# FFN row transposes on VectorE, silu on ScalarE and down products in six PSUM banks, in a gated attention and FFN block

**Profiler page.** One profiled execution on the slowest core, in us unless ns is written; L12 is line 12 of the kernel. 1 busy time (PEld: TensorE's weight loads), 2 busy tenths in 40 slices (PEclk: granted clock), 3 DMA queues, 4 the chain that ended last, 5 costly groups with the idle time before them and its releaser, 6 DMA issues.

```text
span 871.0 us, 12870 instructions
## 1 busy us (share of the span) xinstructions
PE 855.0 (98%) x4087; PEld 706.8 (81%) x4087; DVE 653.3 (75%) x1081; ACT 461.1 (53%) x1130; POOL 403.1 (46%) x344
## 2 busy tenths in 40 slices
PE   8999999999999999999999999999999999999997
PEld 6678888888888887888888888888888888888876
DVE  5988877777786878679688478788487887587882
ACT  5787575756666757546056265165363364461550
POOL 4664555555565665437144444155253256151250
PEclk9999999999999999999999999999999999999999
DMA  9233847272728131567333256043275143243202
GB/s 329 78 107 121 270 153 253 84 241 85 242 97 277 48 133 38 212 234 266 116 120 135 97 187 248 14 165 122 74 247 187 48 164 107 96 171 117 90 38 98
DMA packets 60406, 128.73 MB, mean 148 GB/s; under 512 B 7616, under 2 KB 20416, under 8 KB 60352
## 3 DMA queue, kind: packets, MB, share of 16 engines
q1 hardware_dynamic: 58960, 125.95, 41.9%
q10 hardware_dynamic: 1392, 2.10, 0.7%
HBM read 99.93 MB, written 27.79 MB: 147 GB/s over the span
## 4 chain that ended last, share of the span: by engine, by line
PE 86%; DVE 6%; ACT 3%; issue 1%; DMA 1%; POOL 1%; ACTq 0%; DVEq 0%
PE psum L1880 34%; PE psum L1591 20%; PE psum L1930 18%; PE psum L1660 9%; PE psum L1616 4%; DMA xs<-x_t 1%; PE psum L1704 1%; ACT e L800 1%; POOL hT L705 1%; DVE bn L1055 1%; DVE K L1149 1%; DVE mx L1105 1%; DVE e L1097 0%; DVE qT L1079 0%; DVE mx L1094 0%
## 5 line engine op out<-in xcount | busy, mean ns | idle before, releaser
L1880 PE MATMUL psum<-xv,ring 128*128 128x512 f32 x1344 | 308.0, 390 | 1.0 <-ACT a L985 0.7
L1880 PEld LDWEIGHTS psum<-xv,ring 128*128 128x128 f32 x1344 | 251.3, 188 | 55.1 <-ACT a L985 1.1
L705 POOL TENSOR_TENSOR hT<-th,hT 128x512 fp32r<-128x512 f32 x48 | 86.7, 1806 | 200.7 <-ACT hT L1005 200.7
L1930 PE MATMUL psum<-w_d,hT 128*128 128x512 f32 x768 | 177.7, 390 | 1.3 <-POOL hT L705 0.8
L1930 PEld LDWEIGHTS psum<-w_d,hT 128*128 128x128 f32 x768 | 143.6, 188 | 32.7 <-POOL hT L705 2.0
L554 POOL TENSOR_TENSOR e<-e,rden 128x616 f32<-128x616 f32 x64 | 78.0, 1219 | 110.4 <-DVE rden L1131 75.2
L800 ACT ACTIVATE e<-psum,nmx,q_scale 128x77 f32<-128x77 f32 x256 | 102.9, 428 | 3.1 <-DVE nmx L1111 3.1
L973 ACT ACTIVATE a<-psum 128x512 f32<-128x512 f32 x48 | 28.7, 599 | 131.6 <-PE psum L1880 131.4
L1471 DVE SCALAR_TENSOR_TENSOR acc<-psum,gate_ffn,acc 128x512 f32<-128x512 f32 x64 | 47.6, 749 | 65.1 <-PE psum L1930 65.1
L1660 PE MATMUL psum<-wo,aT 128*128 128x512 f32 x384 | 95.5, 398 | 0.5 <-DVE aT L1079 0.5
L1591 PE MATMUL psum<-xT,wq 128*128 128x512 f32 x360 | 89.1, 398 | 0.4 <-DVE qT L1079 0.4
(11 more groups left out here) (110 smaller groups left out, 1204.7 us busy)
## 6 DMA issues: line engine op xcount, KB each, us to landing
ring<-w_var SPq DMA_DIRECT2D x48, 896.0 KB, 4.6
w_var<-stage SPq DMA_DIRECT2D x12, 896.0 KB, 4.6
x_ln<-x SPq DMA_DIRECT2D x32, 256.0 KB, 4.7
x_res<-x SPq DMA_DIRECT2D x32, 256.0 KB, 5.2
x_mid<-x_res SPq DMA_DIRECT2D x32, 256.0 KB, 2.0
x<-x_mid SPq DMA_DIRECT2D x16, 512.0 KB, 5.6
acc<-x_mid SPq DMA_DIRECT2D x16, 512.0 KB, 6.2
out<-acc SPq DMA_DIRECT2D x32, 256.0 KB, 2.0
```

The costliest lines, as they stand in the source:

```text
L705: nc.gpsimd.tensor_tensor(hT[:, 1, i % HH, j, :], h[:, :], hT[:, 0, i % HH, j, :].bitcast(f32), ALU.subtract).then_inc(h_lo, 1)
L1880: last = nc.tensor.matmul(psum[:, bank, :], stat, mov, start=start and j == 0, stop=j == len(terms) - 1, skip_group_check=not start)
L1930: last = nc.tensor.matmul(m_bank[t % 2][:, :], hT[:, a, m, t // TT, (t % TT) * P:(t % TT + 1) * P], w_d[:, HH * h + m, :], start=m == 0 an ...
```

**Old kernel.**

- median of 3 runs: 872.28 us (872.03 to 872.45)
- the profiled execution: 872.86 us
- its span: 871.0 us
- PE busy: 855.0 us (98%)
- DVE busy: 653.3 us (75%)
- ACT busy: 461.1 us (53%)
- POOL busy: 403.1 us (46%)
- granted TensorE clock: full speed in all 40 slices
- chain that ended last: PE 86%, DVE 6%, ACT 3%, POOL 1%, DMA 1%

**Task.**

```
x = x + tanh(g_xattn) * xattn(layernorm(x), ctx, ctx, Wq, Wk, Wv, Wo)   # 2 x 2048 rows of 512, 16 heads, 77 keys
n = layernorm(x)                                                       # no weight, no bias
gate = n @ (w_gate / 127).T                                            # int32 weights, 1536 x 512
up   = n @ (w_up / 127).T
h    = silu(gate) * up
x = x + tanh(g_ffn) * (h @ (w_down / 127).T)
```

**Modification.** For the second to fourth pair the rows are normalised by GpSimd instead of VectorE, and are then transposed by VectorE in blocks of 32 x 32, from SBUF to SBUF (`x2_t0`, `x2_t1`), in 32 instructions per pair that are spread over the slots of the pair before (`turns`, `FILL`). The row operands are formed from these tiles instead of from PSUM, and the low parts of the sums stand in the place of `x2`. The first pair keeps TensorE's transposes. ScalarE computes silu itself instead of tanh, so the two multiplications of VectorE behind it go away, and the factor 0.5 in `gate_ffn` with them. In the second half of a pair, down products of tiles 2 to 5 go to banks of the gate and up products, and the last three slots of tiles 0 to 2 are held back and mixed with `p4` and `p3` of the last slot. The statistics of the next pair's rows, their loads and the search for the largest weight stand elsewhere. The tile `causal` lies over another, and gaps keep `ring` at the same place as `xv` modulo 256 bytes.

```diff
-            b12 = sb("b12", [P, KH, TB], f32, b2)
-            sb("gap2", [P, 2 * G * GK + 2 * NV * P - PT * D - KH * TB], f32, b2)
+            x2_t1 = sb("x2_t1", [P, KD, TB], f32, b2)
+            sb("gap2", [P, ALIGN], f32, b2)
             ring = sb("ring", [P, 3, 7, KH, P], f32r, b2)
+            x2_t0 = sb("x2_t0", [P, KD, TB], f32, b2)
...
+        def down_bank(h, t):
+
+            bank = {2: set_c[0], 3: set_b[1], 4: set_c[1], 5: set_a[1]}
+            return psum[:, bank[t], :] if h and t in bank else m_bank[t % 2][:, :]
...
# GpSimd, pair(p)
+                    if p + 1 < NP and m in (2, HH - 1):
+                        rstd_ahead(2 * p + 2 + m // 3)
+                        mean_ahead(2 * p + 2 + m // 3)
+                    if p + 1 < NP and m in (2, 3):
+                        normalise(2 * p + 2, range(2 * m - 4, 2 * m - 2))
                     if p + 1 < NP and m == HH - 1:
-                        rstd_ahead(2 * p + 2)
-                        rstd_ahead(2 * p + 3)
+                        normalise(2 * p + 3)
                 if p + 1 < NP:
-                    variants_low(p + 1)
+                    for j in LO_ORDER:
+                        xv_low(p + 1, j, j)
...
# ScalarE
-                nc.scalar.activation(th1[:, :], psum[:, set_a[i % 2], :], ACT.Tanh, scale=0.5 * W_SCALE)\
-                    .then_inc(tanh1_done, 1)
+                nc.scalar.activation(th1[:, :], psum[:, set_a[i % 2], :], ACT.Silu, scale=W_SCALE)\
+                    .then_inc(silu1_done, 1)
...
                 if more:
-                    xv_copy(p + 1, B11, b11_at)
-                tanh2(last)
-                tanh1(last)
+                    xv_round(p + 1, B11)
+                silu2(last)
+                silu1(last)
                 if more:
-                    b12_copy(p + 1)
+                    xv_high(p + 1, T1)
                 h_high(last, 0)
+                if more:
+                    xv_round(p + 1, B21)
                 h_high(last, 1)
                 if more:
-                    xv_high(p + 1, T1)
-                    xv_copy(p + 1, B21, b21_at)
+                    xv_high(p + 1, T3)
                     xv_high(p + 1, T2)
-                    xv_high(p + 1, T3)
                     xv_high(p + 1, T4)
-                    b22_copy(p + 1)
+                    xv_round(p + 1, B22)
...
# VectorE
+            def turn_rows(q, half_of, ops):
+
+                tiles = slice(TT * half_of, TT * half_of + TT)
+                dve.wait_ge(x2_normed, PT * q + TT * (half_of + 1))
+                if q > 1:
+                    dve.wait_ge(xb_lo, nth(XB_ORDER, q - 1, B22))
+                for op in ops:
+                    a, c = divmod(op, HG)
+                    rows = x2[a * HD:(a + 1) * HD, tiles, :].rearrange("p t (k n) -> p t k n", n=P)
+                    to = x2_t[half_of][c * HD:(c + 1) * HD].rearrange("p k (t n) -> p t k n", n=P)
+                    nc.vector.transpose(to[:, :, :, a * HD:(a + 1) * HD], rows[:, :, :, c * HD:(c + 1) * HD])\
+                        .then_inc(x2_turned, 1)
...
-            def silu2(i):
-
-                dve.wait_ge(tanh2_done, i + 1)
-                nc.vector.scalar_tensor_tensor(th2[:, :], th2[:, :], 1.0, c22[:, :], ALU.add, ALU.mult)\
-                    .then_inc(silu2_done, 1)
-
-            def silu1(i):
-
-                dve.wait_ge(tanh1_done, i + 1)
-                nc.vector.scalar_tensor_tensor(th1[:, :], th1[:, :], 1.0, psum[:, set_a[i % 2], :],
-                                               ALU.add, ALU.mult).then_inc(silu1_done, 1)
...
+            FILL = (3, 5, 7, 10, 12, 15, 17, 20, 23)
+
             def first_half(p, more):
                 for t in range(PT):
-                    if more:
-                        stats2(2 * p + 2 + t // TT, t % TT)
-                    elif t < HH:
+                    if not more and t < HH:
                         dve.wait_ge(rd_used, HH)
                         largest(MH + t, w_d[:, 2 * t:2 * t + 2, :].bitcast(f32).rearrange("p m d -> p (m d)"))
                     result(p, 0, t)
-                    if more and t >= PT - 2:
-                        normalise2(2 * p + 2, range(2 * (t - PT + 2), 2 * (t - PT + 2) + 2))
-                if more:
-                    normalise2(2 * p + 3)
+                    if more:
+                        turns(p + 1, range(FILL[t], FILL[t + 1]))
...
-                        silu2(i - 1)
-                        silu1(i - 1)
                         hidden1(i - 1)
                         upper2(i - 1)
                         hidden2(i - 1)
-                    if p == 0 and m < HH or p == NP - 1 and m >= HH:
+                    if p == NP - 1:
                         largest_gu(i)
+                    if more and 1 <= m <= TT:
+                        for t in (2 * m - 2, 2 * m - 1):
+                            stats2(2 * p + 2 + t // TT, t % TT)
+                    if more and m == HH:
+                        turns(p + 1, range(FILL[0]))
+                    if more and HH < m < HH + 4:
+                        at = (23, 26, 29, 32)[m - HH - 1:m - HH + 1]
+                        turns(p + 1, range(at[0], at[1]))
+                    if more and m == MH - 2:
+                        form(p + 1, T1)
+                    if more and m == MH - 1:
+                        form(p + 1, T3)
...
# TensorE, end of pair(p)
-                if more:
-                    turn(p + 1, B11)
-                    turn(p + 1, B12)
+                early, late = range(HH - 2), range(HH - 2, HH - 1)
+                down(p, 1, 0, early)
                 p4(last)
+                down(p, 1, 1, early)
                 p3(last)
-                down(p, 1, 0, range(HH - 1))
-                down(p, 1, 1, range(HH - 1))
+                down(p, 1, 2, early)
+                for t in range(3):
+                    down(p, 1, t, late)
...
-                down(p, 1, 0, range(HH - 1, HH))
-                down(p, 1, 1, range(HH - 1, HH))
-                if more:
-                    turn(p + 1, B22)
-                    turn(p + 1, B21)
-                for t in range(2, PT):
+                for t in range(3):
+                    down(p, 1, t, range(HH - 1, HH))
+                for t in range(3, PT):
                     down(p, 1, t)
```

More of the change, by code:

```diff
@@ L69, in flamingo_gated_block @@
     FIRST = (2, 3, 0, 1)
+    ALIGN = 32
     PT = 2 * TT
@@ L184, in flamingo_gated_block @@
             wide_h = sb("wide_h", [P, MH, P], f32, b3)
[L185 removed]
+        sb("region_b", [P, 2 * H * SK + 2 * NV * P + PT * D + 2 * KD * TB + 21 * KH * P + 2 * ALIGN])
         with ExitStack() as c0:
@@ L190, in flamingo_gated_block @@
             avg = sb("avg", [P, P], f32, c0)
+            causal = sb("causal", [P, HG, SK], f32, c0)
         with ExitStack() as c1:
@@ L214, in flamingo_gated_block @@
         v_full = (v_first, v_late)
+        x2_t = (x2_t0, x2_t1)
+        formed_rows = x2[:, :, :].rearrange("p (v k) n -> p v k n", v=TT)
+        b11, b21 = x2_t0[:, 0:KH, :], x2_t0[:, KH:KD, :]
+        b12, b22 = x2_t1[:, 0:KH, :], x2_t1[:, KH:KD, :]
         psum = ctx.enter_context(nc.psum_tensor("psum", [P, 8, 512], f32))
@@ L272, in flamingo_gated_block @@
         var2_eps, rstd2_ready = sem("var2_eps"), sem("rstd2_ready")
-        x2_normed0, x2_normed, nmean_ready = sem("x2_normed0"), sem("x2_normed"), sem("nmean_ready")
+        x2_normed, nmean_ready = sem("x2_normed"), sem("nmean_ready")
+        x2_turned = sem("x2_turned")
         p1_full, p2_full, p3_full, p4_full, p5_full, p6_full, p7_full = (sem(f"p{i}_full") for i in range(1, 8))
@@ L330, in xv_low_ready, with formed, variant, rounded @@
                 eng.wait_ge(xv_lo, nth(LO_ORDER, q, j))
-        def xv_parts(j):
-            return xv[:, j, 0], xv[:, j, 1], xy[:, j, 1]
+        def formed(q, j):
+            return nth((T1, T3, T2, T4) if q else FORMED, q, j)
+        def variant(q, j):
+            return formed_rows[:, FORMED.index(j)] if q else xy[:, j, 1]
+        def rounded(q, j):
+            return nth((B11, T1, B21, T3, T2, T4, B22) if q else HI_ORDER, q, j)
+        def last_use(j):
+            return {B11: p1_full, B21: p2_full, T4: p4_full, T1: p5_full, T2: p6_full, T3: p7_full, B22: p3_full}[j]
         def pair_of(bank):
             return psum[:, bank:bank + 2, :]
+        TURNS = HG * HG
+        def turned(half, q):
+            return TURNS * (2 * (q - 1) + half + 1)
+        def down_bank(h, t):
+            bank = {2: set_c[0], 3: set_b[1], 4: set_c[1], 5: set_a[1]}
+            return psum[:, bank[t], :] if h and t in bank else m_bank[t % 2][:, :]
         block = ctx.enter_context(nc.Block())
@@ L386, in load_w, with residual @@
                     .then_inc(w_in[i % 3], 16)
-            def residual(n, first=False, ahead=False, keeps=((), ())):
+            def residual(n, first=False, ahead=False, keeps=((), ()), rows_ahead=False):
                 for t in range(TT):
@@ L393, in residual @@
```

(209 more changed lines are left out.)

19 lines of the change are left out of this document (6 added, 13 removed).

**Outcome.** New time over old: 0.9847, so faster.

The changed kernel takes 859.15 us (858.76 to 859.32, 4 runs) against 872.37 us of the kernel before on the same chip (872.03 to 872.48, 4 runs): ratio 0.9847, 95% interval 0.9836 to 0.9859, 13.2 us less.

A forecast was written before the change was run, and what follows sets the result against it. TensorE was taken to bound the kernel in the FFN stage. Crossings (12.2 us) and the last pair's end (up to 2.17 us) sum to 14.3 us, giving 857.9 us; with 1 us for GpSimd, 858.8 us was predicted, range 855 to 865.

The forecast's parts named there:

- The transposes: On TensorE, 32 transposes of the next pair's rows at each of three crossings are removed; sixteen take 1.75 us.
- Transposes and waits of a crossing, 4.06 us: At each crossing from pair to pair, 11.32 us hold products of 7.26 us; the other 4.06 us go, 12.2 us over three.
- the detour over ScalarE, VectorE and GpSimd: At a crossing, the chain leaves TensorE at 592.29 us and returns to an even stream of products at 603.61 us: 11.32 us.
- The wait at the end of the last pair: Last pair's end, 9.43 us around 32 products: six banks and the new order should free up to 2.17 us.
- VectorE's transposes fit: In the first half, 20 transposes and eight accumulations take VectorE 19 us, within about 21.8 us of TensorE work.
- The strongest way to the other side: A VectorE transpose costs 1.3 us, the first half needs 32 us, TensorE waits 10 us in three pairs: about 889 us.
- The new waits: GpSimd, normalising beside its low parts, may fall behind by one or two us in single slots; 1 us added.
- The relief of VectorE: VectorE loses its two silu products in each slot, 0.68 and 1.18 us.

**Why the prediction was right, and what it left out.**

The predicted time was 858.8 us, the measured 859.15 us. The main cause is that TensorE, which bounds the FFN stage, no longer transposes the next pair's rows and no longer waits at the pair ends. In the profiled executions the FFN products, from the first to the last, took 494.27 us before and take 481.58 us now, 12.7 of the 13.6 us by which the span became shorter, at an unchanged rate of 0.227 us each.

- The transposes. The forecast took 96 transposes at 0.109 us from the chain. With 96 unread transposes added to the changed kernel, it took 10.9 us more, 870.02 us. This shows their price, and that TensorE is the bound where they stand.
- Transposes and waits of a crossing, 4.06 us. The 104 products around the crossing from the second to the third pair took 27.69 us and take 23.62 us, 4.07 us less. Of that 3.5 us are the transposes (32 x 0.109), and 0.55 us the wait behind the detour over ScalarE, VectorE and GpSimd: with nothing changed in the old kernel but silu on ScalarE, the detour left the chain and the crossing took 10.77 us instead of 11.32.
- The wait at the end of the last pair, of which "up to 2.17 us" were to be freed. That pair went from 122.33 to 120.04 us, 2.29 us. With two banks and the old order put back, the stretch around 32 products at its end took 9.42 us again, against 9.43 us in the kernel before.
- VectorE's transposes fit. They were put at 0.65 us and take 0.702 us: 20 of them and the 8 accumulations make 20 x 0.702 + 8 x 0.746 = 20.0 us in the 21.8 us of the first half's down products. The strongest way to the other side, transposes of 1.3 us each, did not come.
- The new waits were put at 1 us, for GpSimd. GpSimd is in the chain in the first pair alone, for 0.43 us. The larger part was not forecast: in each of the first three pairs three of VectorE's transposes stand ahead of a sum that TensorE needs, right behind the first half, and the 140 products there take 32.19 us instead of 31.75, 0.44 us each time. Together the waits are 1.75 us.
- The relief of VectorE was put at its two silu products, 0.68 and 1.18 us per slot. About 0.38 us of it came back: the product that makes the hidden values (`c<-c,th`) went from 0.69 to 1.07 us on average (the last section). The fit above holds even so.
- That the sum came out so close is partly luck. The ends of the pairs gave 14.5 us (14.3 in the forecast), the new waits took 0.75 us more than the forecast had for them, and the part of the span outside the four pairs became 0.9 us shorter (0.58 us ahead of them, 0.3 us behind), which the forecast did not have. No cause of that was sought. The forecast's own terms, taken from 872.28 us, give 858.9 and not 858.8 us.

What the forecast did not say is how much the parts need each other. It counted silu on ScalarE as slack and the banks mainly as a gain of the last pair. Silu on ScalarE alone gave the old kernel 1.7 us; but with silu back on VectorE the changed kernel took 871.82 us, no better than before, as VectorE's slot became longer than TensorE's (7.04 against 6.37 us). With two banks and the old order it took 873.55 us, over the kernel before: TensorE waited for a bank while VectorE formed the next operands, and the 104 products of a crossing took 27.64 us again. So at a crossing, which the forecast explained by transposes and a detour alone, the transposes pay only together with the banks and the order. Each of the undone parts costs about the whole gain, so the costs must not be added.

One point of the description of the change is not so: of tiles 0 to 2, the last two slots of the half are held back, not three.

**What to carry to other kernels.**

Work taken from the bounding engine pays in full only if the engine that takes it over still fits between two needs of the bounding one, slot by slot. Count that engine's work in each slot and at each handover, not over the whole span (VectorE went only from 75% to 78% busy, and yet the two silu products more in each slot made it the bound). When operations of the next stage stand between the releases of buffers, give the producer as many buffers as cover the longest of them.

**What the runs showed of the hardware.**

**The place of two operands changes the rate of a product.** With `ring` and `xv` alike modulo 256 bytes in each partition, 188 fp32r products of 128 x 128 by 512 took 42.75 us; with `ring` 128 bytes further on, 43.73 us: 0.2274 against 0.2326 us each, 2.3%, and 865.73 against 859.15 us in all. (One tile that these products do not read, `x2_t0`, moved along.) Only these two places were tried.

**A VectorE operation with both inputs in SBUF was long where GpSimd ran.** The low part of a row operand took 1.22 us with one input in PSUM; from SBUF, in the changed kernel, 1.72 to 3.43 us. What one line's instructions took (count, then min, median and max ns):

```profile
L1343 DVE TENSOR_TENSOR xv<-x_t,xv x9: 1715/2584/3430, 471.1 to 731.0; 128x1024 fp32r<-128x1024 f32 x9
L1343 DVE TENSOR_TENSOR xv<-psum,xv x3: 1224/1225/1226, 349.3 to 367.2; 128x1024 fp32r<-128x1024 f32 x3
```

The timeline of the changed kernel, 562 to 568 us, shows one such pair of instructions:

```profile
562.09 1.29 POOL L735 TENSOR_TENSOR hT<-th,hT 128x512 fp32r<-128x512 f32 x1 [19.88 <-ACT hT L1048]
562.14 1.78 DVE L1504 TENSOR_TENSOR c<-c,th 128x512 f32<-128x512 f32 x1
```

GpSimd began 0.05 us earlier and ended at 563.38 us; VectorE ended at 563.92 us, 0.54 us later, in an operation that takes 0.69 us at its shortest. The Trainium skill, "SBUF — State Buffer", section "Who interferes with whom", says that a VectorE instruction with two SBUF inputs contends with a GpSimd instruction that reads SBUF, and that the order of issue decides which of the two is blocked. The trace agrees: VectorE, the later one here, ended well after GpSimd. In the other order GpSimd is the longer one, as at 461.5 us of the same kernel, where the same GpSimd operation began 0.04 us later and took 1.81 instead of 1.29 us:

```profile
461.50 0.69 DVE L1504 TENSOR_TENSOR c<-c,th 128x512 f32<-128x512 f32 x1
461.54 1.81 POOL L735 TENSOR_TENSOR hT<-th,hT 128x512 fp32r<-128x512 f32 x1 [2.18 <-ACT hT L1048]
```

Taking an operation away can hand this delay on to the next. Of the two silu products one has both inputs in SBUF, and it took 1.18 us on average where the other took 0.68. With silu on ScalarE and nothing else changed, the product `c<-c,th` behind them became longer instead, from 693 to 1,223 ns. The groups of the kernel before and of that kernel, 420 to 870 us:

```profile
L1463 DVE TENSOR_TENSOR c<-c,th 128x512 f32<-128x512 f32 x42 | 29.1, 693 | 4.4
L1451 DVE TENSOR_TENSOR c<-c,th 128x512 f32<-128x512 f32 x42 | 51.4, 1223 | 4.4
```

The transposes have one input, and took 691 to 709 ns wherever they stood.

**A transpose of 32 x 32 blocks costs VectorE what other operations of its length cost.** 512 elements in each of 32 partitions took 702 ns, and a sum of two tiles of 128 x 512 took 0.68 to 0.69 us. VectorE spends 22.5 us per pair (32 x 0.702) on what cost TensorE 3.5 us (32 x 0.109). It is worth it only because TensorE is the bound.

**Silu costs ScalarE what tanh cost.** 590 ns against 597 ns for 128 x 512 from PSUM, and 632 against 625 ns from SBUF.
